# Spectral mixing by VectorE products with the spectrum in PSUM, a table stored in runs of 16 pixels, and the second weight tensor on ScalarE's queue in the first batch

## What was changed

The column transform takes 8 rows of modes at once, read straight from `T1` (the copy `T1s` is gone), in four steps a batch; VectorE scales the result in place in PSUM. The weights come in 32 units of 4 outputs x 512 modes (before: 64 outputs x 64 modes, in 16 units) through a ring of 4 buffers. VectorE multiplies each unit in place by the spectrum in PSUM; TensorE sums over the channels with matmuls of 512 columns against shifted windows of a 0/1 matrix, which put each output into its own row of one PSUM bank. The transposes back stand at the end of the stage, in 8 groups. In batch 0 the second weight tensor is loaded by ScalarE's queue, its first four units ahead of everything else there. In stage (d) a partition holds 16 consecutive pixels, and the table is stored in runs of 4 KB (before: 4 pixels, 1 KB).

```diff
+def units_of(s):
+    m, t = divmod(s, SEG // 2)
+    first = SEG // 2 * m
+    if t < 2:
+        return ()
+    return (first + 2 * (t - 2), first + 2 * (t - 2) + 1) if t < 4 else (first + t,)
...
+        def load_weights(eng, n, k, halves):
+            m, o = k // (SEG // 2), 4 * (k % (SEG // 2))
+            used = value(eng, SEG * n + k - RW + 1)
+            lead(eng)
+            at_least(eng, mixed, used)
+            for half in halves:
+                eng.dma_start(wm[C * half:C * (half + 1), k % RW, :, :],
+                              w_modes[half][:, o:o + 4, GP * m:GP * (m + 1)]).then_inc(wm_loaded[k % RW], 16)
...
-                for kw in range(MODES):
-                    last = mm_(ps_b[1][0:C, 2 * kw:2 * kw + 2], wm[:, u // 2 % 2, :, MODES * (u % 2) + kw],
-                               xds[:, u % 2, kw, :], start=True, stop=True)
+                m = k // (SEG // 2)
+                for i in range(4):
+                    o = 4 * (k % (SEG // 2)) + i
+                    last = mm_(ps_b[1 + m][:, :], summing[:, C - 1 - o:3 * C - 1 - o], wm[:, k % RW, i, :],
+                               start=(o == 0), stop=(o == C - 1))
                 last.then_inc(mixed, 1)
...
+            def scale_weights(n, k):
+                dve.wait_ge(xds_ready, STEPS * n + 2 * (k // (SEG // 2)) + 2)
+                dve.wait_ge(wm_loaded[k % RW], 32 * (SEG // RW * n + k // RW + 1))
+                v_.tensor_tensor(wm[:, k % RW, :, :], wm[:, k % RW, :, :], ps_b[0][:, :].unsqueeze(1).broadcast_to([P, 4, GP]),
+                                 op=ALU.mult).then_inc(wm_scaled, 1)
...
-                    for i in range(2):
-                        px = xd[0:C, u % 2, 2 * half + i, :].rearrange("c (p j) -> c j p", j=J)
-                        for j in range(J):
-                            at = C * (J * i + j)
-                            last = nc.tensor.transpose(ps_b[half][:, at:at + C], px[:, j, :], ident[0:C, 0:C])
+                    px = xd[0:C, u % 2, :, :].rearrange("c g f -> c (g f)").rearrange("c (p k) -> c k p", k=PK)
+                    for i in range(PK // 2):
+                        last = nc.tensor.transpose(ps_b[half][:, C * i:C * (i + 1)], px[:, PK // 2 * half + i, :], ident[0:C, 0:C])
...
-                act.dma_start(tab_v[par][bass.ds(4 * s, 4), :, :].rearrange("g p f -> p g f"), xrows[:, u % 2, :, :])\
+                act.dma_start(tab_v[par][bass.ds(s, 1), :, :].rearrange("s p f -> p (s f)"),
+                              xrows[:, u % 2, :, :].rearrange("p g f -> p (g f)"))\
                     .then_inc(rows_stored[u % 2], 16)
...
+            for k in range(RW):
+                load_weights(act, 0, k, (1,))
             slots(act, lambda s, u: keep_rowdct(0, s, u), first=True)
...
             deviation(0, 0)
-            act.wait_ge(t1_adjusted, 2)
-            slots(act, lambda s, u: stage_b(0, s, u), first=True)
-            stage_b(0, SEG, 0)
+            for k in range(RW, SEG):
+                load_weights(act, 0, k, (1,))
+            modes_to_partitions(0)
             before_c(0)
```

More of the change, by code:

```diff
@@ L63 @@
 PIECES = 4
+PK = 4 * J
+RW = 4
+STEPS = 4
+VG = 8
 C_DR = 0
@@ L73 @@
 C_GM = C_GY + GROUPS + TURN
-C_END = C_GM + P
+C_SUM = C_GM + P
+C_END = C_SUM + 3 * C - 1
 def shape_constants():
@@ L107, in shape_constants @@
     t[0:C, C_GM:C_GM + P] = np.concatenate([same, same], axis=1)
+    for half in range(2):
+        t[C * half:C * (half + 1), C_SUM + C * half + C - 1] = 1.0
     return t.astype(np.float32)
@@ L156, in cut, with loads_of @@
     return a + (b - a) * piece // pieces
+def units_of(s):
[4 more added lines that the diff above has]
+    return (first + 2 * (t - 2), first + 2 * (t - 2) + 1) if t < 4 else (first + t,)
+def loads_of(s):
+    early = {0: (0, 1), 1: (2, 3), 2: (), 3: (4, 5), 4: (6,), 5: (7,),
+             16: (18,), 17: (19,), 18: (), 19: (20, 21), 20: (22,), 21: (23,)}
+    return early[s] if s in early else (s + 2,) if s + 2 < SEG else ()
 def is_end(s):
@@ L198, in spectral_conv_and_sampled_attention @@
         w_modes = [w.rearrange("i o x y -> i o (x y)") for w in (w1, w2)]
-        tab_v = [t.rearrange("(g p j) c -> g p (j c)", p=P, j=J) for t in tab]
+        tab_v = [t.rearrange("(s p k) c -> s p (k c)", p=P, k=PK) for t in tab]
         cst = sb("cst", [P, C_END])
@@ L209, in spectral_conv_and_sampled_attention @@
         gridy = cst[:, C_GY:C_GM]
-        gmean = cst[0:C, C_GM:C_END]
+        gmean = cst[0:C, C_GM:C_SUM]
+        summing = cst[:, C_SUM:C_END]
         ones = sb("ones", [P, P])
@@ L243, in spectral_conv_and_sampled_attention @@
         T1 = sb("T1", [P, 2, KH, C])
[L244 to L247, removed]
+        wm = sb("wm", [P, RW, 4, GP])
+        ofs = sb("ofs", [P, MODES * MODES])
         Vs = sb("Vs", [2 * MODES, 2, KH])
@@ L322, in spectral_conv_and_sampled_attention @@
         bn_done = sem("bn_done")
-        wm_loaded = sems("wm_loaded", 2)
-        t1_staged = sem("t1_staged")
+        wm_loaded = sems("wm_loaded", RW)
+        wm_scaled = sem("wm_scaled")
         coldct_done = sem("coldct_done")
@@ L401, in load_planes, with load_mixing @@
                              ).then_inc(xa_loaded[u % RP], 16)
[L403 to L409, removed]
+            def load_mixing(n, s, halves=(0, 1)):
+                for k in loads_of(s):
+                    load_weights(sp, n, k, halves)
             def load_groups(n, s, u):
@@ L454, in _ @@
             slots(sp, lambda s, u: load_planes(0, s, u, 0), first=True)
-            slots(sp, lambda s, u: load_mixing(0, s, u), first=True)
+            for s in range(SEG):
+                load_mixing(0, s, (0,))
             slots(sp, lambda s, u: load_planes(0, s, u, 1), first=True)
@@ L484, in slot_b @@
                     store_and_load(G0 + SEG + s, u)
-                    load_mixing(n, s, u)
+                    load_mixing(n, s)
                     help_gather(G0 + SEG + s, u)
@@ L500, in batch @@
                 slots(sp, slot_a, first=isinstance(b, int) and b == 0)
-                slots(sp, slot_b)
+                for s in range(SEG):
+                    slot_b(s, s % TURN)
                 slots(sp, slot_c)
@@ L552, in rowdct, with coldct @@
                 last.then_inc(rowdct_done, 1)
[L554 to L561, removed]
+            def coldct(n, t):
+                if t == 0:
+                    ready, kept = value(pe, 2 * (n + 1)), value(pe, SEG * (n + 1))
+                    lead(pe)
+                    pe.wait_ge(t1_written, kept)
+                    pe.wait_ge(t1_adjusted, ready)
+                if t % 2 == 0:
+                    spread = value(pe, SEG * n + SEG // 2 * (t // 2))
+                    lead(pe)
+                    at_least(pe, wm_scaled, spread)
+                at_least(pe, xds_ready, STEPS * n + t)
+                for i in range(MODES // STEPS):
+                    kh = MODES // STEPS * t + i
+                    for half in range(2):
+                        for v in range(2):
+                            a = GP // 2 * (t % 2) + MODES * i
+                            last = mm_(ps_b[0][C * half:C * (half + 1), a:a + MODES],
+                                       T1[:, v, MODES * half + kh, :], Dc[:, v, :], start=(v == 0), stop=(v == 1))
@@ L562, in coldct, with mix @@
                 last.then_inc(coldct_done, 1)
[L564 to L567, removed]
+            def mix(n, k):
+                scaled = value(pe, SEG * n + k + 1)
                 lead(pe)
-                pe.wait_ge(xds_ready, scaled)
-                pe.wait_ge(wm_loaded[u // 2 % 2], loaded)
-                at_least(pe, ofs_ready, kept)
-                for kw in range(MODES):
-                    last = mm_(ps_b[1][0:C, 2 * kw:2 * kw + 2], wm[:, u // 2 % 2, :, MODES * (u % 2) + kw],
-                               xds[:, u % 2, kw, :], start=True, stop=True)
+                pe.wait_ge(wm_scaled, scaled)
+                m = k // (SEG // 2)
[3 more added lines that the diff above has]
+                               start=(o == 0), stop=(o == C - 1))
@@ L575, in mix, with modes_to_partitions @@
                 last.then_inc(mixed, 1)
-            def modes_to_partitions(n, s):
-                kept, left = value(pe, SEG * n + s + 1), value(pe, SEG * n + s)
+            def modes_to_partitions(n):
+                kept = value(pe, 2 * (n + 1))
                 lead(pe)
                 pe.wait_ge(ofs_ready, kept)
[L581 to L595, removed]
+                for g in range(VG):
+                    left = value(pe, VG * n + g - 2)
+                    if g >= 3:
+                        lead(pe)
+                        pe.wait_ge(v_written, left)
+                    for i in range(MODES // VG):
+                        kh = MODES // VG * g + i
+                        last = nc.tensor.transpose(ps_b[g % 3][0:MODES, P * i:P * (i + 1)],
+                                                   ofs[:, MODES * kh:MODES * (kh + 1)], ident)
```

(61 more changed lines are left out.)

## The program it belongs to

```python
# layer 0: x = x + conv(gn(x)); MODES1 = MODES2 = 32
x_dct = _dct1_2d(x)
low  = einsum('bixy,ioxy->boxy', x_dct[:, :, :32, :32],  weights1)
high = einsum('bixy,ioxy->boxy', x_dct[:, :, -32:, :32], weights2)
# low and high are put into a zero spectrum, which goes through _dct1_2d again

# layer 1: x = x + attend(gn(x)); R = 4 sampled pixels for each pixel
Q, K, V = conv1x1(x, Wq, bq), conv1x1(x, Wk, bk), conv1x1(x, Wv, bv)
off = conv1x1(Q, Wo, bo)
rx, ry = clip(gx + off_x, 0, W - 1), clip(gy + off_y, 0, H - 1)   # as int32
Kg, Vg = K and V at pixel ry * W + rx
out = sum over r of sigmoid(sum over c of Q * Kg / 8) * Vg
```

## Baseline

| what | value |
|---|---|
| time, median of 3 runs | 20812.0 us (20811.99 to 20812.62) |
| the profiled execution's own time | 20811.1 us |
| its span in the profile | 20809.2 us |
| GpSimd (POOL) busy | 15221.6 us, 73% |
| VectorE (DVE) busy | 9906.8 us, 48% |
| TensorE matmuls (PE) busy | 9452.2 us, 45% |
| ScalarE (ACT) busy | 2134.6 us, 10% |
| mean DMA rate | 86 GB/s |

### Profiler output for the unedited kernel

The page is one execution under the profiler, slowest core; times in us unless marked ns, Lnnn a source line. Parts: engine busy times, 40 slices in busy tenths (PEclk is TensorE's granted clock), DMA queues, the critical chain, the costliest instruction groups (busy, mean ns, idle before and its releaser), DMA issues.

```text
span 20809.2 us, 291951 instructions
## 1 busy us (share of the span) xinstructions
PE 9452.2 (45%) x44598; PEld 7034.6 (34%) x44598; DVE 9906.8 (48%) x17140; ACT 2134.6 (10%) x6659; POOL 15221.6 (73%) x16132
## 2 busy tenths in 40 slices
PE   8455434554346543464334643346434564322222
PEld 8344223442235322353223522235223442211111
DVE  2444544445444554445544455444544445444444
ACT  1011100111001110111101110011110111000000
POOL 0577777777777777777777777777777777777777
PEclk9555555555555555555555555555555555555555
DMA  8455342543326433363333633345343453421111
GB/s 165 115 85 91 96 96 71 88 92 96 94 69 92 92 97 90 69 94 93 96 85 74 95 93 97 80 78 93 94 98 75 82 92 96 96 47 41 42 41 40
DMA packets 2191711, 1779.47 MB, mean 86 GB/s; under 512 B 1432080, under 2 KB 1563152, under 8 KB 2189968
## 3 DMA queue, kind: packets, MB, share of 16 engines
q1 hardware_dynamic: 1469072, 961.39, 22.3%
q0 software_dynamic: 516096, 529.51, 13.9%
q10 hardware_dynamic: 204800, 272.73, 3.9%
HBM read 1359.58 MB, written 402.65 MB: 85 GB/s over the span
## 4 chain that ended last, share of the span: by engine, by line
POOL 70%; issue 23%; PE 2%; ACTq 2%; DVE 1%; POOLq 1%; DMA 1%; ACT 0%; DVEq 0%; SPq 0%
POOL rows L522 70%; PE ps_b L573 1%; ACTq L374 1%; ACTq L379 1%; PE ps_b L551 1%; DMA xd<-x 0%; POOLq L171 0%; DVE prod L962 0%; DVE prod L956 0%; DVE score L960 0%; POOLq L178 0%; PE ps_b L611 0%; PE ps_b L633 0%; DVE x1o L827 0%; DMA rows<-x_rows,idx 0%
## 5 line engine op out<-in xcount | busy, mean ns | idle before, releaser
L522 POOL DMA_INDIRECT rows<-x_rows,idx x16128 | 15221.4, 944 | 5570.9 <-issue 4917.3
L689 PE MATMUL ps_y<-cst,ysum 128*65 128x128 f32 x4096 | 1113.3, 426 | 8410.9 <-DVE xg L972 8392.4
L956 DVE TENSOR_TENSOR prod<-rows,ps_a 128x1040 f32<-128x1040 f32 x1024 | 1267.2, 1237 | 7501.2 <-DMA rows<-x_rows,idx 4417.7
L689 PEld LDWEIGHTS ps_y<-cst,ysum 128*65 128x65 f32 x4096 | 736.1, 220 | 10096.5 <-issue 10096.5
L696 PE MATMUL ps_y<-yT,wv 65*64 65x512 f32 x2048 | 1991.3, 1076 | 2518.3 <-ACT yT L1036 2517.4
L668 PE MATMUL ps_qo<-wqo,xg 65*128 65x73 f32 x8192 | 2156.7, 444 | 9.9 <-ACT wqo L1036 6.3
L668 PEld LDWEIGHTS ps_qo<-wqo,xg 65*128 65x128 f32 x8192 | 1997.8, 328 | 181.8 <-issue 150.6
L966 DVE TENSOR_REDUCE ysum<-prod 128x260 f32<-128x1040 f32 x1024 | 1974.0, 1928 | 106.0 <-DVE prod L962 0.5
L573 PE MATMUL ps_b<-xds,wm 128*64 128x2 f32 x16384 | 1844.1, 249 | 0.3
L573 PEld LDWEIGHTS ps_b<-xds,wm 128*64 128x64 f32 x16384 | 1823.2, 203 | 49.7 <-issue 49.7
L962 DVE TENSOR_TENSOR prod<-rows,ps_a 128x1040 f32<-128x1040 f32 x1024 | 1267.1, 1237 | 400.9 <-ACT ps_a L1169 400.9
(11 more groups left out here) (101 smaller groups left out, 6493.5 us busy)
## 6 DMA issues: line engine op xcount, KB each, us to landing
xa<-in_x SPq DMA_DIRECT2D x512, 512.0 KB
wm<-in_L_conv_weights SPq DMA_DIRECT2D x256, 1024.0 KB
rows<-x_rows SPq DMA_DIRECT2D x16384, 0.2 KB
rows<-x_rows ACTq DMA_DIRECT2D x16384, 0.2 KB
rows<-x_rows,idx POOLq DMA_INDIRECT x16128
x<-x1o ACTq DMA_DIRECT2D x256, 512.0 KB
xg<-x SPq DMA_DIRECT2D x1024, 128.0 KB
xd<-x SPq DMA_DIRECT2D x256, 512.0 KB
```

The lines of the kernel that those rows point to most:

```text
L522: nc.gpsimd.indirect_dma_start(out=rows[:, v, k, 0:C], out_offset=None, in_=tab[par], in_offset=bass.IndirectOffsetOnAxis(ap=idx[:, u % RR ...
L689: last = nc.tensor.transpose(ps_y[0:CA, P * j:P * (j + 1)], ysum[:, j, :], ident)
L956: v_.tensor_tensor(prod[:, :, :].rearrange("p (j r) c -> p j r c", j=J), rows[:, v, :, :].rearrange("p (j r) c -> p j r c", j=J), q_px, op ...
```

## Measured

New time over old: 0.9941, so faster.

The changed kernel takes 20689.2 us (median of 4 runs, 20687.99 to 20690.08) against 20812.25 us before: ratio 0.9941, 95% interval 0.9929 to 0.9954. That is 123 us less. The profiled execution has a span of 20687.9 us.

The account below looks back on a forecast made before the run. GpSimd's gathers were taken to bound the kernel, so only batch 0's preparation counts: 20812 us less 71 for the mixing stage and 10 for the table stores gives about 20731 us, range 20685 to 20785.

Parts of the forecast that it names:

- the frame: Whole kernel: gathers bound it, 16,128 at about 1.25 us, 20.14 ms untouched; only the stretch before the first gather counts.
- VectorE's added products in the loop: Later batches: VectorE gains work but has half of its time free, and GpSimd should not notice.
- the size of the mixing stage: Batch 0: about 283 us before, 212 us after (mixing 162, column transform 25, scaling 5, transposes 20), 71 us saved.
- The mixing was put at 162 us: Batch 0: 256 wide matmul instructions, 275 us at clock 0.5, 138 at 1.0, fed nearly without gaps, 162 at about 0.85.
- The clock of 0.85: TensorE's assumed clock in batch 0's mixing, taken near the 0.81 of the next stage.
- the same price: Batch 0's mixing: a 512-column matmul instruction takes 1.074 us at the lower clock.
- Column transform and scaling: Batch 0's mixing stage after the change: column transform 25 us, scaling 5 us.
- The transposes at the end: Batch 0's mixing stage after the change: transposes, now at its end, 20 us.
- Stores of the table in runs of 4 KB: Table stage, where TensorE waits 56.5 us for xd: 4 KB instead of 1 KB should give back some 10 us.
- the weights would come faster than the 115 GB/s of before: Mixing's weight loads: 2 KB runs from two queues should beat 115 GB/s, since 262 GB/s were moved a stage later.
- The strongest way to slower: Batch 0's mixing: clock stays 0.5, stage 340 us, 57 more, kernel about 20860 us; chance of slower 0.08.

## Looking back

### Why the prediction was right, and where its terms were off

What was said of the frame held. GpSimd's gathers bound the kernel, so only the time ahead of the first gather counts: from the first gather to the end it was 20155.2 us before and 20156.5 us after, and 122.6 us went from what lies ahead of it. VectorE's added products in the loop did not reach GpSimd, whose idle time between gathers stayed at 4917 to 4918 us.

The main cause of the gain is the mixing of the first batch, which has nothing to hide under. Its 2,048 narrow matmul instructions held TensorE for 230.6 us; 256 wide ones hold it for 118.3 us, with 20.0 us of waits, and the stage around them shrank from 293.6 to 166.6 us. It took two changes together: with the wide matmuls and the weights still in runs of 256 bytes the kernel took 20742.5 us, 70 less than before; with the narrow matmuls and the weights in runs of 2 KB 20812.5 us, nothing less; with both 20689.2 us. Of the 127 us, 34.7 lie beside the matmuls, in the column transform, which now takes 8 rows at once, and the transposes, which now stand at the end; no run put these back alone.

The forecast was 20731 us, 81 less than before, and 123 less were measured: 20689.2 us lies in the range, 4 us from its lower end. The step that failed is the size of the mixing stage: 212 us were put on it after the change, 71 less than before, and it takes 166.6 us, 127 less. By terms:

- The mixing was put at 162 us: 256 instructions at 1.074 us for the lower clock, scaled to a clock of 0.85 and fed without gaps. It took 142.4 us, of which 5.3 are column transform, so 137.1. The clock of 0.85 was borrowed from the stage that follows; in the kernel before this very stage had stood at 1.00, and in the mixing after it was 0.99. At full clock the same price gives 138 us. The price was too high as well: 1.074 us is how long one instruction lasts, and the next starts before it ends; two of them took 1.94 us together, 0.97 each at the lower clock (the row stands below). In the mixing eight took 3.69 us, 0.46 each, so all of them 118.3 us and not 138. Against this, TensorE was not fed without gaps: it waited 20.0 us for products. That these last two errors nearly cancel is luck.
- Column transform and scaling, taken at 25 + 5 us, need 8.5 us ahead of the first product and 5.3 us between the two halves. The transposes at the end, taken at 20 us, need 9.5 us.
- The statistics at the start of the stage were left out, before (283 us were worked out for 293.6, of which the statistics are 6.6) and after (6.2 us).

So 212 + 6.2 - 24.9 (mixing) - 16.2 (column transform and scaling) - 10.5 (transposes) = 166.6 us. The row of the kernel before that gives the lower price:

```profile
692.45 1.94 PE L696 MATMUL ps_y<-yT,wv 65*64 65x512 f32 x2 [4.68 <-ACT yT L1036]
```

Two smaller terms were wrong. Stores of the table in runs of 4 KB were to give back 10 us, because TensorE waits 56.5 us for the planes there. They gave nothing: the table stage took 131.9 us before, 133.5 us after, and 132.0 us with the short stores put back alone. What TensorE waits for is the load into two buffers, not the store; in the chain each buffer's turn is about 2 us of transposes and 5.2 to 6.8 us of loading:

```profile
442.17 2.01 PE ps_b L672 x16
444.35 6.83 DMA xd<-x
451.68 2.01 PE ps_b L672 x16
453.86 6.71 DMA xd<-x
```

That the store's runs do not shorten this loading is shown; why is not. And the loading of weights by ScalarE's queue beside the first planes, which the prediction did not price, made the row transform end 3.8 us later. It paid: with both weight tensors on SyncE's queue the row transform ended 4.1 us earlier, but the mixing took 155.6 us instead of 142.4, the first gather came 6.8 us later, and the kernel took 20702.8 us.

That the weights would come faster than the 115 GB/s of before was right: 221 GB/s on average in the mixing. It was even needed: at the 159 GB/s that short runs gave, TensorE waited 61.2 us for its products instead of 20.0. The Trainium skill, "DMA: Bandwidth & Descriptors", section Specifications, asks for transfers of at least 512 B for line rate. These runs agree in direction: runs of 256 bytes gave 159 GB/s, runs of 2 KB 221 GB/s, on the same two queues with the same bytes.

The strongest way to slower, a clock of 0.5 through the whole mixing and a stage of 340 us, did not come about: the clock was 0.99 and the stage took 166.6 us.

### What to carry to other kernels

When one engine runs without a break from its first instruction to the end, the only time to win is ahead of that first instruction; look there for work that is hidden everywhere else. Replacing many narrow matmuls by few wide ones moved the limit to the next thing in line, here the weights' transfer: a change of layout that is worth nothing by itself may be worth much once the main change is made (here 53 us beside 70), so judge them together. A stage's clock is not to be borrowed from its neighbour, and a matmul's price is read from how long a row of them takes together, not from the mean time of one.

### What the runs showed of the hardware that was not expected

- The DMA engines' busy share, as the profile gives it, can pass 1 and does not say how much more they could move. With runs of 256 bytes one queue under the narrow matmuls showed 0.91 at 117 GB/s, although nothing moved between its loads and 153 to 155 GB/s during most of each; two queues under the wide matmuls showed 1.24 at 158 GB/s. With runs of 2 KB and wide matmuls one queue showed 0.97 at 203 GB/s and two 0.93 at 221 GB/s, with stretches of 280 to 350 GB/s.
- TensorE kept a granted clock of 0.99, near its upper level of 2.4 GHz, through the mixing, where it was busy 122.4 of 142.4 us and waited for products again and again. In the stage after it, busy 96.1 of 107.9 us with other matmuls, the mean was 0.62. A higher busy share did not mean a higher clock. Nor was the clock of that stage the same in every execution: the same instructions ran at 0.80 in the kernel before and at 0.74 when only the runs of its weights had changed, and the stage took 108.9 and 109.9 us.
- 256 products of 2,048 elements on VectorE, 579.5 us in all, left the gathers as they were: 15221.4 us for 16,128 before, 15221.9 us after.
